# Graph attention and a mixture of experts on one core: layer norm 1 folded into W, the shared down product two groups behind, weight loads seven experts ahead

### What is the reference?

```python
# x: 64 graphs x 128 nodes x 256, adj: 128 x 128, all f32
def layernorm(x): return (x - x.mean(-1)) / sqrt(x.var(-1) + 1e-5)

def gnn(X, A, W, a):
    h = einsum('bnf,fo->bno', X, W)                    # W: 256 x 128
    e = h @ a[0] + swapaxes(h @ a[1], 1, 2)
    e = leaky_relu(e, 0.2) + -1e9 * (1 - A)
    out = einsum('bij,bjo->bio', softmax(e), h)
    return concatenate([out, h], -1)

def ffn(x):                                            # 8192 tokens, 16 experts, top 3
    shared = (silu(x @ Sg.T) * (x @ Su.T)) @ shared_down.T
    affinity = sigmoid(x @ gate_w.T)
    sel = top_k(affinity + expert_bias, 3)
    gating = affinity[sel] / (affinity[sel].sum() + 1e-9)
    return shared + sum(gating[k] * expert(sel[k])(x) for k in range(3))

x = x + gnn(layernorm(x), adj, W, a)
x = x + ffn(layernorm(x))
```

### What was edited?

The shared down product and its additions to X run at lag -2 instead of -1, so that two steps follow the loop. Layer norm 1 is folded: the column means of W (and of W a) are subtracted from it once, x is read a second time from device memory by SyncE's queue and transposed as it is, and 1/deviation is applied as the scale of the copy of h, in four activations instead of two. The order of the parts on ScalarE, VectorE and TensorE is another. The ring is filled with all of experts 2 to 7 at the start of the second part, ahead of list tile 5, and the first tile of an expert e causes, five tiles later, the load of expert e + 7. What VectorE waits for before a tile's weights comes from a new row of the table.

```diff
--- before.py
+++ after.py
@@ -53,16 +53,16 @@
 WX = KD * WIDE + KF * D
 RING = 8
 EARLY = 4
-VALUES = 5
+VALUES = 6
 AHEAD = 5
 BUFS = 8
 REUSED = 20
 IN_FLIGHT = 4
 SP_PADS = 10
 EARLY_STORES = GROUPS - 4
-LATE = 1
 KEPT = 2
-PREFETCH = 3
+PREFETCH = RING - 1
+BEHIND = 5
 
 
 C_ID, C_LOW = 0, P
@@ -180,7 +180,7 @@
             names = "abc"[:len(shape)]
             return flat.rearrange("p (%s) -> p %s" % (" ".join(names), " ".join(names)), **dict(zip(names, shape)))
 
-        xn1 = in_slot(0, 0, 2 * GS, D).rearrange("p (i j) d -> p i j d", i=2)
+        xin = in_slot(0, 0, 2 * GS, D).rearrange("p (i j) d -> p i j d", i=2)
         xnT = in_slot(0, 2 * GS * D, KD, GS * P)
         att = in_slot(1, 0, GS, P)
         prob = in_slot(1, GS * P, GS, P)
@@ -258,8 +260,9 @@
         s_ln1 = [sem(f"ln1_step{i}") for i in range(2)]
         s_ex = [sem(f"guess_step{i}") for i in range(2)]
         s_nt = [sem(f"newton_step{i}") for i in range(5)]
-        s_xn1 = sem("xn1_ready")
-        s_t1 = sem("xn1_transposed")
+        s_mean = sem("column_means")
+        s_xin = [sem(f"x_again{i}") for i in range(2)]
+        s_t1 = sem("x_transposed")
         s_xnT = sem("xnT_ready")
         s_h = sem("h_product")
         s_hsb = sem("h_ready")
@@ -351,10 +354,13 @@
             for n in range(GROUPS - 4, GROUPS):
                 body(n, n % 4, n // 4)
 
-        def late_groups(eng, body):
-
-            for n in range(GROUPS, GROUPS + LATE):
-                body(n, n % 4, n // 4)
+        def first_late(eng, body):
+
+            body(GROUPS, 0, GROUPS // 4)
+
+        def second_late(eng, body):
+
+            body(GROUPS + 1, 1, GROUPS // 4)
 
         def ahead(n, u, r, lag):
 
@@ -450,7 +456,12 @@
                 sp.dma_start(og[bass.ds(g + 0, 1)].squeeze(0), X1[:, bass.ds(4 * g, GS), :]).then_inc(
                     s_store[0 if early else 1], 16)
 
-            stages(sp, (2, expert_weights), (-1, store_group))
+            def load_again(c, p, r):
+
+                wait(sp, s_t1, c - 1)
+                sp.dma_start(xin[:, p], xg[bass.ds(c + 0, 1)].squeeze(0)).then_inc(s_xin[p], 16)
+
+            stages(sp, (4, load_again), (2, expert_weights), (-2, store_group))
 
 
             sp.wait_ge(s_counted, 1)
@@ -483,13 +494,10 @@
 
             def next_expert(m):
                 first = sp.value_load(table[0:1, 2, bass.ds(m, 1)], min_val=0, max_val=1)
-                done = m - PREFETCH if isinstance(m, int) else sp.to_reg(m - PREFETCH)
                 with sp.If(first == 1):
                     e = sp.value_load(table[0:1, 0, bass.ds(m, 1)], min_val=0, max_val=E - 1 - PREFETCH)
 
-                    if not (isinstance(m, int) and m <= PREFETCH):
-                        sp.wait_ge(s_const, 16 * CONSTS)
-                        sp.wait_ge(s_dn, done)
+                    sp.wait_ge(s_dn, m)
                     sp.wait_ge(s_w, 16 * (e + PREFETCH))
                     sp.dma_start(ring[:, bass.ds((e + PREFETCH) % RING, 1)].squeeze(1).bitcast(F32),
                                  split_w[bass.ds(e + (PREFETCH - KEPT), 1)].squeeze(0)).then_inc(s_w, 16)
@@ -498,17 +506,20 @@
 
             for m in range(AHEAD):
                 load_tile(m, m)
-            stages(sp, (-1, store_group), groups=late_groups)
-            for e in range(KEPT, PREFETCH):
+            stages(sp, (-2, store_group), groups=first_late)
+            stages(sp, (-2, store_group), groups=second_late)
+            for e in range(KEPT, RING):
                 sp.dma_start(ring[:, e].bitcast(F32), split_w[e - KEPT]).then_inc(s_w, 16)
 
             def step_b(j, u, r):
                 if listed(j, AHEAD):
                     load_tile(j + AHEAD, (u + AHEAD) % 8)
-                if listed(j, 0):
-                    next_expert(j)
+                if listed(j, -BEHIND):
+                    next_expert(j - BEHIND)
 
             each_tile(sp, step_b)
+            for m in range(SLOTS + DRAIN - BEHIND, SLOTS):
+                next_expert(m)
             for i in range(BUFS):
                 sp.wait_ge(s_ys[i], 16 * (SLOTS // BUFS + 1))
 
@@ -630,14 +641,6 @@
                                                 accum_out=psums[:, j:j + 1])
                 last.then_inc(s_exp, 1)
 
-            def norm1(c, p, r):
-                wait_alone(act, s_nt[4], c + 1)
-                wait(act, s_t1, c - 1)
-                for j in range(GS):
-                    last = nc.scalar.activation(xn1[:, p, j], X1[:, bass.ds(4 * c + j, 1)].squeeze(1), ACT.Identity,
-                                                bias=ln[:, p, 0, 1, j:j + 1], scale=ln[:, p, 0, 0, j:j + 1])
-                last.then_inc(s_xn1, 1)
-
             def copy_probT(b, p, r):
                 act.wait_ge(s_tp, b + 1)
                 wait(act, s_out, b)
@@ -654,9 +657,11 @@
 
                 wait(act, s_out, c - 1)
                 wait(act, s_xh1, c - 1)
-                for i in range(2):
-                    last = nc.scalar.activation(hsb[:, p, 2 * i:2 * i + 2],
-                                                p_h[i][:, 0:2 * (O + 2)].rearrange("p (j n) -> p j n", j=2), ACT.Copy)
+                act.wait_ge(s_nt[4], c + 1)
+                for j in range(GS):
+                    at0 = (j % 2) * (O + 2)
+                    last = nc.scalar.activation(hsb[:, p, j], p_h[j // 2][:, at0:at0 + O + 2], ACT.Copy,
+                                                scale=ln[:, p, 0, 0, j:j + 1])
                 last.then_inc(s_hsb, 1)
 
             def norm2(b, p, r):
@@ -705,10 +710,10 @@
                     split_high(0, 0, 0)
 
             high0, high1 = gated_high(0), gated_high(1)
-            stages(act, (0, copy_x2T), (-1, shared_silu), (3, norm1), (0, exp_logits), (2, exp_scores), (3, copy_xnT),
-                   (4, guess), (1, guess_last), (2, split_next), (-1, high0), (2, copy_probT), (-1, high1), (3, copy_h),
-                   (1, norm2), (0, rows_high), (3, split_shared), (3, slope), by_four=(norm2,))
-            stages(act, (-1, shared_silu), (-1, high0), (-1, high1), groups=late_groups)
+            stages(act, (2, slope), (0, copy_x2T), (2, exp_scores), (2, split_next), (0, exp_logits), (-1, shared_silu),
+                   (3, copy_xnT), (4, guess), (1, guess_last), (2, copy_probT), (0, rows_high), (1, norm2), (-1, high0),
+                   (-1, high1), (3, copy_h), (3, split_shared), by_four=(norm2,))
+            stages(act, (-1, shared_silu), (-1, high0), (-1, high1), groups=first_late)
             act.wait_ge(s_counted, 1)
             for e in range(SP_PADS, E):
                 pad_list(act, e, s_pad[1])
@@ -766,7 +771,11 @@
             nc.vector.tensor_scalar(mask[:], mask[:], NEG / SLOPE, None, ALU.mult).then_inc(s_prep, 1)
             dve.wait_ge(s_wa, 1)
             nc.vector.tensor_copy(wext[:, :, O:O + 2],
-                                  p_h[0][:, 0:2 * KD].rearrange("p (k c) -> p k c", k=KD)).then_inc(s_prep, 1)
+                                  p_h[0][:, 0:2 * KD].rearrange("p (k c) -> p k c", k=KD))
+            nc.vector.memset(mean_of, 1.0 / D).then_inc(s_prep, 1)
+            dve.wait_ge(s_mean, 1)
+            nc.vector.tensor_tensor(wext[:], wext[:], p_h[1][:, 0:O + 2].unsqueeze(1).to_broadcast([P, KD, O + 2]),
+                                    ALU.subtract).then_inc(s_prep, 1)
 
             def split_low(m, p):
 
@@ -815,7 +824,7 @@
                     if k == 0:
                         dve.wait_ge(s_ex[1], t + 1)
 
-                        wait(dve, s_xn1, min(t - 1, GROUPS) if isinstance(t, int) else t - 1)
+                        wait(dve, s_hsb, min(t - 1, GROUPS) if isinstance(t, int) else t - 1)
                         wait(dve, s_x2, t - 4)
                     else:
                         dve.wait_ge(s_nt[k], t + 1)
@@ -983,13 +992,14 @@
             newton0, newton1, newton2, newton3 = (newton(k) for k in range(4))
             deviation_last, newton0_last, newton1_last, newton2_last, newton3_last = (
                 only_last(f) for f in (deviation, newton0, newton1, newton2, newton3))
-            stages(dve, (1, add_graph0), (2, attention0), (1, add_graph1), (2, attention1), (1, add_graph2), (4, stats1_0),
-                   (1, add_graph3), (-1, gated0), (4, stats1_1), (0, route0), (4, deviation), (1, deviation_last),
-                   (0, route1), (-1, gated1), (0, route2), (0, route3), (4, newton0), (1, newton0_last), (0, route4),
+            stages(dve, (1, add_graph0), (1, add_graph1), (2, attention0), (2, attention1), (-2, sum0), (4, stats1_0),
+                   (-2, sum1), (1, add_graph2), (4, stats1_1), (1, add_graph3), (4, deviation), (1, deviation_last),
+                   (0, route0), (0, route1), (0, route2), (0, route3), (4, newton0), (1, newton0_last), (0, route4),
                    (4, newton1), (1, newton1_last), (0, route6), (4, newton2), (1, newton2_last), (0, route7),
-                   (4, newton3), (1, newton3_last), (-1, low0), (0, route8), (0, route9), (0, route10), (-1, low1),
```

(45 more changed lines are left out.)

### What does the profiler show before the change?

How to read it: one execution, slowest core, us unless ns; L and a number is a source line. 1 busy time by engine, 2 the same in 40 slices (tenths; PEclk the granted TensorE clock), 3 DMA queues, 4 the chain that set the end, 5 groups by cost and what they waited for, 6 DMA issues and landing times.

```text
span 990.4 us, 25326 instructions
## 1 busy us (share of the span) xinstructions
PE 854.4 (86%) x5295; PEld 741.9 (75%) x5296; DVE 590.2 (60%) x1909; ACT 561.5 (57%) x1449; POOL 560.1 (57%) x445
## 2 busy tenths in 40 slices
PE   1688888878888866589999999999999989879994
PEld 1577777767777755478888888888888867768883
DVE  2588879868888755245555555555555544335552
ACT  2798978877887641235555555555555544425552
POOL 3127776774776665346656656666665545526564
PEclk9989999998999887699999999999999998989997
DMA  8466676654556335766666677766666887877573
GB/s 276 171 222 230 231 257 224 240 210 170 205 203 218 125 112 168 203 152 107 104 107 107 104 164 120 161 108 106 104 109 106 198 224 168 206 245 115 97 107 41
DMA packets 90253, 161.47 MB, mean 163 GB/s; under 512 B 11872, under 2 KB 76000, under 8 KB 86624
## 3 DMA queue, kind: packets, MB, share of 16 engines
q0 software_dynamic: 41728, 63.04, 34.4%
q1 hardware_dynamic: 47616, 97.09, 30.7%
q10 hardware_dynamic: 864, 0.84, 0.4%
HBM read 73.51 MB, written 87.41 MB: 162 GB/s over the span
## 4 chain that ended last, share of the span: by engine, by line
PE 57%; DMA 14%; DVE 9%; ACT 8%; issue 7%; SPq 3%; POOL 1%; POOLq 0%; DVEq 0%; ACTq 0%
PE bank L1187 16%; PE bank L1188 15%; PE bank L1189 15%; DMA ring<-split_w 6%; PE bank L1243 4%; PE bank L1273 4%; DMA ring<-in_weights 3%; DVE sxl L951 2%; DVE shl L963 2%; DMA xl<-lists 2%; ACT ring L629 1%; ACT ring L637 1%; PE bank L1161 1%; DMA out<-ysb,dest 1%; POOL lists L536 1%
## 5 line engine op out<-in xcount | busy, mean ns | idle before, releaser
L570 POOL DMA_INDIRECT out<-ysb,dest x208 | 323.6, 1556 | 257.4 <-ACT ysb L735 183.2
L536 POOL DMA_INDIRECT lists<-ring,pos x192 | 200.8, 1046 | 125.7 <-DVE pos L945 66.4
L1059 DVE TENSOR_TENSOR xTl<-bank,xTh 128x256 fp32r<-128x256 f32 x208 | 88.4, 425 | 195.1 <-ACT xTh L719 173.5
L724 ACT ACTIVATE hTh<-bank 128x256 fp32r<-128x256 f32 x208 | 79.8, 384 | 215.2 <-PE bank L1273 214.3
L1187 PE MATMUL bank<-ring,xTh 128*128 x416 | 187.1, 450 | 5.4 <-DVE xTl L1059 4.6
L1188 PE MATMUL bank<-ring,xTh 128*128 x416 | 168.2, 404 | 0.0
L1189 PE MATMUL bank<-ring,xTl 128*128 x416 | 167.9, 404 | 0.0
L1065 DVE TENSOR_TENSOR hTl<-bank,hTh 128x256 fp32r<-128x256 f32 x208 | 88.4, 425 | 85.7 <-ACT hTh L724 85.2
L1187 PE MATMUL bank<-ring,hTh 128*128 x416 | 135.0, 325 | 0.3 <-DVE hTl L1065 0.3
L719 ACT ACTIVATE xTh<-bank 128x256 fp32r<-128x256 f32 x208 | 79.9, 384 | 90.4 <-PE bank L1243 90.3
L1189 PE MATMUL bank<-ring,hTl 128*128 x416 | 117.5, 283 | 0.0
(11 more groups left out here) (148 smaller groups left out, 1694.3 us busy)
## 6 DMA issues: line engine op xcount, KB each, us to landing
xl<-lists SPq DMA_DIRECT2D x208, 136.5 KB, 2.1
split_w<-ring SPq DMA_DIRECT2D x14, 1536.0 KB, 5.9
ring<-split_w SPq DMA_DIRECT2D x14, 1536.0 KB, 6.6
ring<-in_weights SPq DMA_DIRECT2D x17, 768.0 KB, 7.9
X<-in_x POOLq DMA_DIRECT2D x16, 512.0 KB, 7.6
out<-X SPq DMA_DIRECT2D x16, 512.0 KB, 6.0
out<-ysb,dest POOLq DMA_INDIRECT x208, 3.9
lists<-ring,pos POOLq DMA_INDIRECT x192
```

Of the source, the lines that this page charges most:

```text
L536: nc.gpsimd.indirect_dma_start(out=lists, out_offset=bass.IndirectOffsetOnAxis(ap=pos[p][:, i:i + 1], axis=0), in_=x2[p][:, j, :], in_offs ...
L570: nc.gpsimd.indirect_dma_start(out=rows, out_offset=bass.IndirectOffsetOnAxis(ap=dest[u][:, 0:1], axis=0), in_=ysb[u][:], in_offset=None, ...
L724: nc.scalar.activation(hTh[:, u % 2].rearrange("p k t -> p (k t)"), p_hT[u % 2][:, 0:FF], ACT.Copy).then_inc(s_hh, 1)
L1059: nc.vector.tensor_tensor(xTl[:, u % 2].rearrange("p k t -> p (k t)"), p_xT[u % 2][:, 0:D], xTh[:, u % 2].rearrange("p k t -> p (k t)").bi ...
```

### How long did it take before?

| | |
|---|---|
| median of 3 runs | 996.52 us (990.23 to 996.89) |
| the profiled execution | 992.49 us, span 990.4 us |
| TensorE busy | 854.4 us (86%) |
| VectorE, ScalarE, GpSimd busy | 590.2, 561.5, 560.1 us |
| mean granted TensorE clock | 0.95 |
| last step of the first part ends, first list tile on TensorE | about 380, 407.3 us |
| DMA in 380 to 420 us | share 0.73, 203 GB/s |
| loads into the ring in the second part are issued at | 410.0, 418.4, 581.1, 616.8, 780.4, 787.3, 801.4, 809.0, 816.5, 852.5, 860.1, 867.1, 873.7, 880.6 us |
| one such load | 1536 KB, 6.6 us to landing |

### What did the forecast say?

No engine alone was the limit in the first part, but VectorE's 18.2 us a step was taken to set the new step of 18.9. Sum: 996.5 - 26 - 14 + 22 = 978.5; predicted 979 us, range 958 to 997.

### What happened to the run time?

Slower: a run takes 6.7% more time than it did.

The changed kernel takes 1059.32 us (median of 4, 1058.35 to 1060.72) against 993.38 us (988.76 to 996.89) for the kernel before: a ratio of 1.067, 95% interval 1.061 to 1.073. It is 66 us slower where 17 us less were forecast. The profiled execution took 1059.29 us, with a span of 1057.3 us.

What follows compares the result with a forecast made beforehand.

Steps and rivals of the forecast that it cites:

- The step that failed: First part: VectorE keeps 18.2 us a step, so 18.9 expected for 20.2; 12 steps give 1.3 us each.
- The down product out of the step's chain: First part: down product and its addition leave the chain; the last four steps, chain-bound, give 2.5 to 3 us each.
- Layer norm 1's 2.4 us a group: First part, ScalarE: four activations of 591 ns removed, 2.4 us per group; extra copies of h cost some 0.4 back.
- The second read of x: First part: 8.4 MB more to read, said to fit beside a DMA share of 0.65; no loss counted.
- The second part: After the first part's 16 groups: gain 14 us from loads no longer made, loss 22 us from six loads together.
- the burst of six weight loads: Second part, ahead of list tile 5: 10.5 MB at 273 GB/s, 38 us; TensorE waits 23 longer; loss 22.
- the loads that go later on: Second part, 860:900: one-after-another weight loads that hold back list tiles, those of experts 9 to 12, go; gain 14 us.
- A later burst of loads: Second part: the earlier burst at 780 to 823 stays; no gain or loss given.
- The strongest way to slower: Both parts: VectorE holds the step at 20.2, burst at 203 GB/s takes 52 us; 1019 us; slower by over 1% 0.13.

### Why was the prediction wrong?

**Main cause.** ScalarE's new order takes the high split of the next expert's weights ahead of the exponentials of the logits and of silu. Those weights arrive in a single buffer that VectorE frees late in a step, and SyncE issues their load behind 2.5 MB of other transfers (two stores and the second read of x); they landed 9.0 to 11.5 us after the issue. ScalarE waited 63.6 us for them in 14 steps where it had waited 1.5, and the mean step of the first part went from 20.9 to 24.4 us. With that one part moved back the kernel took 1018 us instead of 1059; with it alone moved early in the kernel before, that kernel went from 996 to 1094. The cause is shown from both sides.

**The rest of the 66 us.** With the split late the changed kernel was still 22 us slower than the kernel before beside it. With the scaled copy of h moved ahead of the second norm and the high halves as well, it was 10.7 us slower (1003.6 against 992.9): another 11 us went with TensorE's wait for that copy at its routing ranks, 46.5 us in all and 4.8 after the move. In the kernel before, the down product stood just ahead of the ranks in TensorE's list, and no such wait shows; that the product covered it is argued, not shown. The fold alone, in the old order, took 1006.5 against 992.9: 14 us, 8 of them before the first step. The amounts are each from one move and overlap; they need not add up.

**The step that failed** is the one from busy time to the length of a step. The prediction took VectorE's busy time, 18.2 us a step, as what a step would come to, with 0.7 us on top: 18.9 for 20.2, a gain of 1.3 us in each of the twelve steady steps, and of 26 in the first part with the last four. Measured, the first twelve steps took 25.9 us each, and VectorE was busy in them for about 17.9. The new lists were read for what had gone from the chain (down product, addition), not for what each part would now find when its turn came. The kernel before had the warning in it: ScalarE's wait for weights was 1.5 us in all, the split stood in the middle of its list, and SyncE issued the load at 169.3 us, in a step that ScalarE began with the copies at 170.6. A load that lands 7.9 us later is there at 177; the new place asks for it before silu, which began at 173. The start of the sum was off as well: 20.2 us was one step near the end, where the first twelve took 20.9, and the 18.2 came from the busiest window; over 100 to 350 us VectorE was busy 17.2 us a step.

**The down product out of the step's chain.** The prediction expected 2.5 to 3 us from each of the last four steps, which it took to be bound by that chain. This half was right: the last three steps took 18.6 us each for 20.5 in the kernel before, and 16.5 with the split late and the copy of h early; with the fold alone they stayed at 20.2. The later down product and the new orders were never run apart, so it isn't shown which of them did it. In the first twelve steps nothing was gained: with both misplaced parts put right they took 22.1 us, against 20.9 in the kernel before and 21.3 with the fold alone. What makes the other 0.7 us or so is open.

**Layer norm 1's 2.4 us a group** was counted as work off ScalarE. It was gone from ScalarE (184.96 us busy in 100 to 350 us with the fold alone, 199.52 before), but it had stood where ScalarE would otherwise wait for TensorE to finish the shared up product and the transposes; with the fold alone ScalarE waited 18.5 us for the transposes instead, and the mean step was 21.1 us for 20.9.

**The second read of x** was set at nothing, since 8.4 MB fit beside a DMA share of 0.65. In bandwidth they do: the share in 150 to 200 us was 0.61. But its place in SyncE's order delays what stands behind it: putting the weights ahead of it, in the changed kernel, gave 21 of the 66 us back. At the start it costs too. The raw transposes wait for x to come a second time, while layer norm 1 worked on the copy that was already there. First transposes of x in TensorE's list, the kernel before and the changed one (start us, us, what, in brackets the wait before it and what ended it):

```profile
19.71 1.94 PE L1130 MATMUL bank<-cs,ring 128*128 128x128 f32 x8 [5.88 <-ACT ring L637]
```

```profile
25.09 1.94 PE L1151 MATMUL bank<-cs,ring 128*128 128x128 f32 x8 [9.35 <-DMA ring<-in_x]
```

The prediction had no term for the start, where 13.7 us were lost; 8.1 us with the fold alone, and 7.4 with both misplaced parts put right, most of the 10.7 us that were left there.

**The second part** was right in kind, and both sizes were too large: a loss of 22 us was forecast for the burst of six weight loads, a gain of 14 for the loads that go later on. The burst holds back the sixth list tile, as said (start us, us to landing, what):

```profile
481.79 22.99 DMA xl<-lists
```

TensorE waited 18.7 us at a stretch for it. From the first list tile to the sixth there are 31.4 us where there were 18.8: a loss of 12.6, not 22. The 10.5 MB were reckoned at 273 GB/s, 38 us; between 480 and 500 us the queues moved 407 GB/s at a share of 1.01, and from the first of the two stores (475.75) to the landing of the tile there were 29 us. The loads for experts 9 to 12 are gone, and from the sixth tile to the end it takes 552.5 us instead of 564.4: a gain of 11.9, not 14. A later burst of loads stays, as predicted: five between 874.8 and 909.5 us. Together 0.8 us were lost; 8 were predicted.

**The strongest way to slower** that the prediction gave (VectorE holding the step at 20.2 us, a slower burst, 1019 us in all) named neither cause; the real one left VectorE less busy, not more.

**TensorE's clock** was lower too. Most of the first part, 100 to 350 us, the kernel before and then the changed one (window, its length, busy us and instructions of TensorE, its weight loads, VectorE, ScalarE and GpSimd, granted clock, DMA share, GB/s):

```profile
100.00:350.00 250.00, 209.13 (x1406) 183.42 (x1404) 205.22 (x731) 199.52 (x432) 167.14 (x156) 0.96 0.59 207
```

```profile
100.00:350.00 250.00, 190.35 (x1195) 172.79 (x1194) 173.32 (x629) 153.83 (x350) 122.16 (x125) 0.86 0.58 201
```

The mean matmul of one kind, the last of the three products of halves in the shared gate and up (128x512), took 393 ns before and 455 ns after, with granted clocks of 0.96 and 0.86, so more of the time was at the lower level (1.2 GHz, for 2.4). The Trainium skill, "TensorE: Matmul & The Clock Gate", section "What's actually happening", says that activity releases the throttle; this agrees, as the longer waits came with the lower clock. No run here separates the clock from the waits, so what it adds to the loss is open.

**What stays open.** Whether the fold can pay at all (x loaded earlier at the start, the weights ahead of it, the transposes earlier in TensorE's list) was not tried, nor the weights ahead of x together with the split late, nor the down product a group later on its own.

### What carries over to other kernels?

When a part of a software pipeline moves within an engine's list, look up when its input is there: for data that a DMA brings, that is the moment its buffer is freed, plus all that is issued ahead on the same queue, plus the landing. An in-order engine that reaches it too early makes everything behind it wait, and where the buffer for the next load is only freed behind it, the loop through the load and the wait sets the length of a step. An engine's busy time is only a floor for a step: work taken from an engine that would then wait for another gains nothing. And a mean over a loop can hide two changes: here, with both parts put right, it was the same as before because the steady steps were longer and the last three shorter.

### What did the runs show of the hardware that was not expected?

Six loads of 1536 KB issued together on one queue, with stores ahead of them, ran at 407 GB/s between 480 and 500 us; the highest rate in a window of the kernel before that had been read was 273 GB/s, in a stretch where the share of the DMA engines was 0.80. A rate taken from that window, with its share under 1, was no measure of this burst.
